# First attention of layer two: first queries between the last latent tiles, query pieces sent by pairs of heads, rotary products ahead of a tile's norm

## What was changed

For turn 0, W moves behind latent tile 3 and the first four query blocks behind the latent projections from step 6 on; the latents take the banks `turned` and `out`, so `aux` is free for them. The first two blocks are rotated ahead of a tile's norm. `stage` has four slots, one for each kind of block. A rotary block is sent in two halves, one for each pair of heads, and the second halves go behind the third block; a round waits for the pieces of its own pair only. On SyncE's queue all pieces of a turn now go ahead of `load_outputs(i)` and `load_queries(i + 1)`. VectorE's later functions are moved up in the file unchanged, and the old loops over the latents go.

```diff
     PV_STEPS = 3
-    AFTER = 2
     SCALE = float(1.0 / np.sqrt(np.float32(HD + ROT)))
 
     KINDS = 4
     BLOCKS = BATCH * KINDS
-    SLOTS = 3
+    SLOTS = 4
     DEEP, BEHIND = 3, 2
     OF_KIND = (2, 3, 0, 1)
-    SPREADS = (G, G, 2, 2)
+    HALF_SPREADS = 2
     early, late = {}, {}
     for i in range(TURNS):
-        for u in range(BLOCKS):
+        for u in range(0 if i >= 1 else KINDS, BLOCKS):
             early[PER * i - 12 + 2 * u] = [("C", i, u)]
         for t in range(TILES):
             late[PER * i + 15 + 2 * t] = [("E", i, t)]
-        late[PER * i - 14] = [("W", i, 0), ("W", i, 1)]
+        if i >= 1:
+            late[PER * i - 14] = [("W", i, 0), ("W", i, 1)]
         late[PER * i + 14] = [("G", i, 0), ("G", i, 1)]
-    FIRST, LAST = min(late), max(late)
-    order = [f for r in range(FIRST, LAST + 1) for f in early.get(r, []) + late.get(r, [])]
+    FIRST, LAST = min(early), max(late)
+    TURN_LATENTS, WEIGHTS_AT, QUERIES_AT = 2, 3, 6
+    order = [("W", 0, 0), ("W", 0, 1)] + [("C", 0, u) for u in range(KINDS)] + [
+        f for r in range(FIRST, LAST + 1) for f in early.get(r, []) + late.get(r, [])]
     FILL = {f: at for at, f in enumerate(order)}
 
     def place(r):
@@ -2353,13 +2355,13 @@
         pr, qt = divmod(rest, QT)
         return i, b, pr, qt, r // QT
 
-    def spread_until(block):
-
-        return sum(16 * SPREADS[x % KINDS] for x in range(block % SLOTS, block + 1, SLOTS))
-
-    def last_in_slot(block, slot):
-
-        return block - (block - slot) % SLOTS
+    def pieces(kind, pr):
+
+        return range(2 * pr, 2 * pr + 2) if kind < 2 else range(2) if kind - 2 == pr else ()
+
+    def spread_until(i, b):
+
+        return 16 * HALF_SPREADS * (BATCH * i + b + 1)
 
...
-        part_a, part_b = by_cos[:, :, 0:ROT], by_sin[:, :, 0:ROT]
+        part_a, part_b = n.sb("part_a", [P, 2, ROT]), n.sb("part_b", [P, 2, ROT])
         stage = n.sb("stage", [P, SLOTS, 2, SEQ], F32R)
...
-        s_spread = [n.sem(f"spread{i}") for i in range(SLOTS)]
+        s_spread = [[n.sem(f"spread_{half}{kind}") for kind in range(KINDS)] for half in ("first", "second")]
...
+        def latent_bank(t):
+            return (turned, out)[t % 2][:, :, :].rearrange("p t q -> p (t q)")[:, 0:NA]
...
-            def spread_out(i, u):
-                b, kind = divmod(u, KINDS)
-                block = BLOCKS * i + u
-                sp.wait_ge(s_qhi, block + 1)
-                pairs = BATCH * i + b
+            def wait_piece(i, b, kind):
+                sp.wait_ge(s_qhi, BLOCKS * i + KINDS * b + kind + 1)
                 if kind < 2:
-                    sp.wait_ge(s_rotlo, 2 * pairs + kind + 1)
+                    sp.wait_ge(s_rotlo, 2 * (BATCH * i + b) + kind + 1)
                 else:
-                    sp.wait_ge(s_latlo, 2 * pairs + kind - 1)
+                    sp.wait_ge(s_latlo, 2 * (BATCH * i + b) + kind - 1)
+
+            def spread_out(i, b, kind, pr):
+                into, done_by = qT[:, :, :, bass.ts(b, SEQ)].bitcast(F32), s_spread[pr][kind]
+                of = stage[:, kind, :, :].bitcast(F32)
+                for j in pieces(kind, pr):
+                    if kind < 2:
+                        rows = slice(LAT + 32 * kind, LAT + 32 * kind + 32)
+                        sp.dma_start(into[rows, :, j, :], of[32 * j:32 * j + 32, :, :]).then_inc(done_by, 16)
+                    else:
+                        sp.dma_start(into[0:LAT, :, 2 * pr + j, :],
+                                     of[LAT * j:LAT * (j + 1), :, :]).then_inc(done_by, 16)
+
+            def spread_all(i, b):
                 if i >= 1:
                     sp.wait_ge(s_scores, PER * (i - 1) + PAIRS * QT * (b + 1))
-                into, done_by = qT[:, :, :, bass.ts(b, SEQ)].bitcast(F32), s_spread[block % SLOTS]
-                of = stage[:, block % SLOTS, :, :].bitcast(F32)
-                if kind < 2:
-                    rows = slice(LAT + 32 * kind, LAT + 32 * kind + 32)
-                    for j in range(G):
-                        sp.dma_start(into[rows, :, j, :], of[32 * j:32 * j + 32, :, :]).then_inc(done_by, 16)
-                else:
-                    for e in range(2):
-                        sp.dma_start(into[0:LAT, :, 2 * (kind - 2) + e, :],
-                                     of[LAT * e:LAT * (e + 1), :, :]).then_inc(done_by, 16)
+                for kind in range(3):
+                    wait_piece(i, b, kind)
+                    spread_out(i, b, kind, 0)
+                spread_out(i, b, 0, 1)
+                spread_out(i, b, 1, 1)
+                wait_piece(i, b, 3)
+                spread_out(i, b, 3, 1)
 
             load_queries(0)
-            load_outputs(0)
             for i in range(TURNS):
+                for b in range(BATCH):
+                    spread_all(i, b)
+                load_outputs(i)
                 if i + 1 < TURNS:
                     load_queries(i + 1)
-                for u in range(KINDS):
-                    spread_out(i, u)
-                if i >= 1:
-                    load_outputs(i)
-                for u in range(KINDS, BLOCKS):
-                    spread_out(i, u)
...
+            for t in range(TILES):
+                add_key(t)
+            add_rotated(0, 0)
+            rotated_lo(0, 0)
...
-                act.activation(lat_tok[:, t, :], aux[t % 2][:, 0:NA], ACT.Copy).then_inc(s_acopy, 1)
+                act.activation(lat_tok[:, t, :], latent_bank(t), ACT.Copy).then_inc(s_acopy, 1)
...
             def slot_free(block):
                 if block >= SLOTS:
-                    act.wait_ge(s_spread[block % SLOTS], spread_until(block - SLOTS))
+                    i, u = divmod(block - SLOTS, BLOCKS)
+                    b, kind = divmod(u, KINDS)
+                    for pr in range(PAIRS):
+                        if len(pieces(kind, pr)) > 0:
+                            act.wait_ge(s_spread[pr][kind], spread_until(i, b))
...
-            act.wait_ge(s_scale, 1)
+            for t in range(TILES + TURN_LATENTS):
+                if t < TILES:
+                    mean_squares(t)
+                if t >= TURN_LATENTS:
+                    transposed_hi(t - TURN_LATENTS)
+                if t == WEIGHTS_AT:
+                    act.wait_ge(s_scale, 1)
+                    rotary_weights_hi(0)
+                    for k in range(2):
+                        absorbed_weights_hi(0, k)
+            rotated_hi(0, 0)
+            latent_hi(0, 2)
+            latent_hi(0, 3)
...
+            for t in range(TILES + TURN_LATENTS):
+                if t >= QUERIES_AT + 1 and t < QUERIES_AT + 3:
+                    rotate(0, t - QUERIES_AT - 1)
                 if t < TILES:
                     dve.wait_ge(s_acopy, t + 1)
...
+                if t >= TURN_LATENTS:
+                    transposed_lo(t - TURN_LATENTS)
+                if t == WEIGHTS_AT:
+                    rotary_weights_lo(0)
+                    for k in range(2):
+                        absorbed_weights_lo(0, k)
+            latent_lo(0, 2)
+            latent_lo(0, 3)
...
-                    last = mm3(pe, aux[t % 2][:, 0:NA], pair(m.xnT_hi, m.xnT_lo, slice(None), k, bass.ts(t, P)),
+                    last = mm3(pe, latent_bank(t), pair(m.xnT_hi, m.xnT_lo, slice(None), k, bass.ts(t, P)),
...
+                if i == 0 and kind == 0:
+                    pe.wait_ge(s_llo, 2 * QT * (b + 1))
...
-                if pr == 0 and qt == 0:
-                    for slot in range(SLOTS):
-                        pe.wait_ge(s_spread[slot], spread_until(last_in_slot(BLOCKS * i + KINDS * (b + 1) - 1, slot)))
+                if qt == 0:
+                    for kind in range(KINDS):
+                        if len(pieces(kind, pr)) > 0:
+                            pe.wait_ge(s_spread[pr][kind], spread_until(i, b))
...
+            for t in range(TILES + TURN_LATENTS):
+                if t < TILES:
+                    project_latents(t)
+                if t >= TURN_LATENTS:
+                    turn_latents(t - TURN_LATENTS)
+                if t == WEIGHTS_AT:
+                    for k in range(2):
+                        absorb_weights(0, k)
+                if t >= QUERIES_AT:
+                    project_queries(0, t - QUERIES_AT)
+            pe.wait_ge(s_llo, 2 * TILES)
```

More of the change, by code:

```diff
@@ L2503, in _, with add_key @@
             pool.tensor_scalar(q_scale[:, :], q_norm[:, :], SCALE, None, ALU.mult).then_inc(s_scale, 1)
-            for t in range(TILES):
+            def add_key(t):
                 pool.wait_ge(s_krot, 3 * t + 3)
@@ L2562, in transposed_hi @@
                 act.activation(latT_hi[:, 0:3, bass.ts(t, P)], turned_at(t), ACT.Copy).then_inc(s_lhi, 1)
[L2564 to L2568, removed]
             def copy_second(r):
@@ L2677, in transposed_lo @@
                                   ALU.subtract).then_inc(s_llo, 1)
[L2679 to L2692, removed]
             def maximum(r):
@@ L2754, in output_lo @@
```

(15 more changed lines are left out.)

## What the kernel has to compute

```python
q = _rms_norm(x @ wq_a.T, q_norm_w) @ wq_b.T          # 192 query latents, 32 heads of 128 + 64
q_nope, q_pe = (q[..., :QK_NOPE], q[..., QK_NOPE:])
q_pe = _apply_rope(q_pe, cos[None, :, None, :], sin[None, :, None, :])
kv = x @ wkv_a.T
kv_c, k_pe = (kv[..., :KV_LORA], kv[..., KV_LORA:])   # 64 latents, 64 rotary
k_pe = _apply_rope(k_pe, cos[None, :, :], sin[None, :, :])
kv_up = _rms_norm(kv_c, kv_norm_w) @ wkv_b.T
...
scores = (jnp.einsum('bshd,bthd->bhst', q_nope, k_nope) + jnp.einsum('bshd,btd->bhst', q_pe, k_pe)) * scale
scores = jnp.where(causal[None, None], scores, jnp.finfo(scores.dtype).min)
probs = jax.nn.softmax(scores, axis=-1)
out = jnp.einsum('bhst,bthd->bshd', probs, v).reshape(b, s, NH * V_DIM)
return out @ wo.T
```

## Baseline

| | before |
|---|---|
| median of 3 runs (lowest to highest) | 2263.75 us (2261.89 to 2265.6) |
| the profiled execution's own time | 2262.22 us |
| its span in the profile | 2259.0 us |
| busy: PE, DVE, ACT, POOL | 92%, 62%, 52%, 37% |
| mean granted clock of TensorE | 0.954 |

### Profiler output for the unedited kernel

One profiled execution on the slowest core, in us unless ns is written; L12 is line 12 of the kernel. 1 busy time (PEld: TensorE's weight loads), 2 busy tenths in 40 slices (PEclk: granted clock), 3 DMA queues, 4 the chain that ended last, 5 costly groups with the idle time before them and its releaser, 6 DMA issues. The chain is left out here.

```text
span 2259.0 us, 33216 instructions
## 1 busy us (share of the span) xinstructions
PE 2068.7 (92%) x11536; PEld 1480.2 (66%) x11536; DVE 1391.4 (62%) x2513; ACT 1164.2 (52%) x2691; POOL 828.4 (37%) x1000
## 2 busy tenths in 40 slices
PE   5999987999999999999988689999999985899988
PEld 3333355777888888888766567777777674754457
DVE  5888564535666666666646456666666565567756
ACT  4677543245655655655534455555555433335553
POOL 0000100235545545545430145554455313537611
PEclk8999978999999999999999799999999986989999
DMA  3000012671112021021011334433443102743301
GB/s 117 1 1 1 5 71 78 186 242 38 33 53 66 24 62 56 30 66 47 20 38 49 106 92 112 111 90 99 113 96 88 37 24 69 183 80 73 71 24 38
DMA packets 95538, 157.68 MB, mean 70 GB/s; under 512 B 11967, under 2 KB 33471, under 8 KB 93198
## 3 DMA queue, kind: packets, MB, share of 16 engines
q1 hardware_dynamic: 85774, 134.19, 21.1%
q0 software_dynamic: 9600, 21.38, 3.7%
HBM read 90.51 MB, written 31.46 MB: 54 GB/s over the span
## 5 line engine op out<-in xcount | busy, mean ns | idle before, releaser
L2528 POOL TENSOR_TENSOR attn1a_probs<-attn1a_probs,attn1a_recip 128x128 f32<-128x128 f32 (+3 forms) x256 | 178.9, 720 | 232.7 <-DVE attn1a_recip L2711 232.0
L1889 POOL TENSOR_TENSOR attn0b_probs<-attn0b_probs,attn0b_recip 128x128 f32<-128x128 f32 (+3 forms) x256 | 196.0, 787 | 185.3 <-DVE attn0b_recip L2133 185.2
L2584 ACT ACTIVATE attn1a_probs<-attn1a_scores,attn1a_negmax 128x128 f32<-128x128 f32 (+3 forms) x256 | 132.7, 523 | 174.0 <-DVE attn1a_negmax L2697 172.8
L1993 ACT ACTIVATE attn0b_probs<-attn0b_scores,attn0b_negmax 128x128 f32<-128x128 f32 (+3 forms) x256 | 132.8, 524 | 122.4 <-DVE attn0b_negmax L2126 121.8
L1440 DVE TENSOR_REDUCE attn0a_negmax<-attn0a_by_query 128x2 f32<-128x1024 f32 x128 | 151.9, 1219 | 10.2 <-PE attn0a_by_query L1557 10.2
L2697 DVE TENSOR_REDUCE attn1a_negmax<-attn1a_scores 128x2 f32<-128x256 f32 (+3 forms) x128 | 105.4, 824 | 70.0 <-PE attn1a_scores L2886 70.0
L1882 POOL TENSOR_TENSOR attn0b_q_cos<-attn0b_q_cos,attn0b_q_swap 128x512 f32<-128x512 f32 x64 | 84.2, 1315 | 159.6 <-DVE attn0b_q_swap L2115 159.6
L2001 ACT ACTIVATE attn0b_probsT_hi<-attn0b_turned 128x256 fp32r<-128x256 f32 (+3 forms) x128 | 90.1, 704 | 88.5 <-PE attn0b_turned L2277 86.9
L2126 DVE TENSOR_REDUCE attn0b_negmax<-attn0b_scores 128x2 f32<-128x256 f32 (+3 forms) x128 | 105.0, 820 | 46.9 <-PE attn0b_scores L2266 46.9
L2898 PE MATMUL attn1a_turned<-ident_f,attn1a_probs 128*128 128x128 f32 x640 | 115.6, 279 | 8.8 <-DVE attn1a_probsT L2705 7.4
L2112 DVE TENSOR_TENSOR attn0b_q_cos<-attn0b_aux,attn0b_cos_q 128x512 f32<-128x512 f32 x60 | 41.5, 692 | 115.9 <-ACT attn0b_q_swap L2014 115.9
(11 more groups left out here) (516 smaller groups left out, 6217.9 us busy)
## 6 DMA issues: line engine op xcount, KB each, us to landing
pre<-in_b_o SPq DMA_DIRECT2D x16, 1024.0 KB, 5.4
attn1a_qT<-attn1a_stage SPq DMA_DIRECT2D x128, 128.0 KB, 2.4
attn1a_qT<-attn1a_stage SPq DMA_DIRECT2D x64, 256.0 KB, 3.8
attn0b_vals<-attn0b_v_out SPq DMA_DIRECT2D x16, 512.0 KB, 4.0
attn0b_keys<-attn0b_part SPq DMA_DIRECT2D x32, 256.0 KB, 4.2
pre<-in_b_q SPq DMA_DIRECT2D x8, 1024.0 KB, 7.7
attn0b_kT<-attn0b_keys SPq DMA_DIRECT2D x64, 128.0 KB, 2.8
pre<-in_b_kv SPq DMA_DIRECT2D x5, 1024.0 KB, 6.4
```

What stands on the lines that cost most here:

```text
L1889: pool.tensor_tensor(x, x, recip[:, r % DEEP, e:e + 1].broadcast_to([P, (qt + 1) * P]), ALU.mult).then_inc(s_scaled, 1)
L1993: act.activation(probs[:, r % DEEP, e, 0:width], scores[r % 2][:, e, 0:width], ACT.Exp, bias=negmax[:, r % 2, e:e + 1], accum_out=sums[:, ...
L2528: pool.tensor_tensor(x, x, recip[:, r % DEEP, e:e + 1].broadcast_to([P, (qt + 1) * P]), ALU.mult).then_inc(s_scaled, 1)
L2584: act.activation(probs[:, r % DEEP, e, 0:width], scores[r % 2][:, e, 0:width], ACT.Exp, bias=negmax[:, r % 2, e:e + 1], accum_out=sums[:, ...
```

## Forecast, written ahead of the run

TensorE was taken to bound the rounds and latency the attention's start. Seven turns at 13 us (11 wait, 2 lower clock) make 91 us, less 11 at the start: 80 us slower, 2342 us, 8 in 10 between 2310 and 2366.

## Timing with the edit

New time over old: 1.0424, so slower.

The changed kernel took 2358.7 us (median; 2357.45 to 2362.08) against 2262.88 us: slower by 95.8 us, ratio 1.0424 with a 95% interval of 1.041 to 1.0439. The profiled execution's span is 2355.4 us, the mean granted clock 0.938.

What follows compares the result with a forecast made beforehand.

Steps and rivals of the forecast that it cites:

- a wait put into TensorE's list is paid in full: Layer two's first attention, 1345 to 1810 us: TensorE, busy 460.36 of 465.00 us, bounds the rounds, so added waits count fully.
- the start gains 10 to 12 us: Start of layer two's first attention: latency bounds the 28 us before the first scores; the change takes away 10 to 12 us.
- three sources for the gain: At that start: W and four query blocks between latent tiles, a fourth slot, first scores needing half the rotary pieces.
- each wait is 11 us: At W in each of seven turns: next turn's query weights, queued behind pieces and output weights, land 11 us late.
- the two transfer times named for it: On the weight queue: 1024 KB of output weights take 5.0 us; 512 KB of the 896 KB query weights take 4.7 us.
- the lower clock behind each wait costs 2 us: After each wait TensorE runs at the lower level, 0.63 against 0.40 us for the same product; 2 us allowed.
- The sum: Whole kernel: 13 us in each of seven turns, 91 us, less 11 at the start: slower by 80 us.
- The other way that the time might have ended: At W: seven loads land before TensorE arrives, only the start's gain counts, about 2252 us; faster by over 0.2%: 0.04.

## Afterwards

### Why the prediction was right in its mechanism, and where a size was off

The main cause: the next turn's query weights are now loaded too late. W, the two products that fold the key weights into them, cannot start without them. Their load was moved behind all query pieces of the turn (the finished query blocks that are sent to their heads' places) and behind the output weights on the one queue, and the last of these pieces comes from a query block that TensorE makes in the same round as W. So W waits for the load in each of the first seven turns, 91.8 us in all (0 before). With that one load put back ahead of the pieces the changed kernel took 2252.4 us instead of 2358.7; with the new order alone in the old kernel it took 2370.0 us.

- **That a wait put into TensorE's list is paid in full.** Right. TensorE was busy 460.36 of 465.00 us in the later rounds of the kernel before, and nothing caught up later: a turn went from 63.18 to 78.75 us, 15.57 us, of which the wait is 13.07 us (0.15 us before).
- **That the start gains 10 to 12 us.** Right. The first scores start 11.35 us earlier, and with the late load taken away the whole kernel was 11.9 us faster than before. The prediction named three sources for the gain and priced none of them, so this bears out the total alone.
- **That each wait is 11 us.** The mechanism was right, the size was not: 13.1 us. This is the term of the sum that was too small. The query weights were put at landing some 8.5 us after the queue is done with the pieces, although the two transfer times named for it, 5.0 and 4.7 us, make 9.7 us one after the other, with 512 KB still unpriced. From there to the last landing it took 10.3 us (1376.42 to 1386.7): 2.8 us until the last of the five loads is issued, and then 7.5 us instead of the 4.5 us that the same 256 KB took without 1152 KB ahead. With the query weights ahead of the output weights the landing took 4.5 us again, the wait 9.2 us and the kernel 2334.6 us. The Trainium skill, "DMA: Bandwidth & Descriptors", section "Queues, rings and completion order", says that each DMA engine takes the descriptors of one queue in ring order; the traces agree, with 7.5 against 4.5 us for the same load behind and ahead of the same bytes.
- **That the lower clock behind each wait costs 2 us.** Right in kind, a quarter too small: 15.57 - 13.07 + 0.15 = 2.65 us. W, sixteen products, took 1390.18 - 1386.74 = 3.44 us at a granted clock of 0.50; before, it took 2.04 us (1368.85 to 1371.05, less the wait of 0.16 us) at 1.00; the scores behind W took 2.71 us against 1.48 us. The Trainium skill, "TensorE: Matmul & The Clock Gate", Part 1, has an idle array at 1.2 GHz and a busy one at 2.4 GHz; the trace agrees, with 0.50 and then 1.00 behind the wait.
- **The sum.** Predicted 80 us slower, measured 95.8. With the measured terms: 91.8 of waits, 7 x 2.65 = 18.6 of lower clock, less 11.35 at the start and 2.3 that W waited in the seven turns before (1.36 and six times 0.15 to 0.16): 96.8 us, 1 us more than measured. Of the 16 us that were missing, the wait's size, 2.1 us a turn, is worth 15, and the lower clock 4.6; the earlier waits of W and the start, left out or put a little low, take 2.7 back.

The other way that the time might have ended, near 2252 us if the loads landed ahead of W, is what the kernel does once the load is put back: 2252.4 us.

What stays open: how the start's 11.35 us divide among the first queries between latent tiles, the fourth slot and the halves. In one execution with the load put back and each rotary block sent for both pairs of heads at once, instead of first for the pair that is needed first, the first scores came 2.65 us later, counted from the first W, and the next W 1.9 us later. This suggests that sending by pairs holds about 2 us, but a single execution does not show it as a timed difference; the other parts were not tried one by one.

### What to carry to other kernels

On a queue that issues in program order, as SyncE's does here, a load stands behind every wait of what is ahead of it: when transfers are reordered, look for each load at the latest thing that must happen before its issue, and set that against the round of its first reader. A load needed a turn later goes ahead of the transfers that wait for this turn's work, as soon as its buffer is free; the Trainium skill, "DMA: Bandwidth & Descriptors", section "Rules for kernel authors", puts it as issuing early and waiting late, and here that order was worth 106 us (2358.7 against 2252.4 us). A change that helps the first turn should be read once more at the steady turns, which pay its cost seven times.

### What the runs showed of the hardware

- The landing time of a load depends on what else is issued around it on the same queue: 256 KB took 4.5 us with the 640 KB of the other query weights ahead, and 7.5 us with 1152 KB more; the 1024 KB of output weights went from 5.0 us, issued with only 128 KB in the 13 us ahead of them and nothing in the 5 us behind, to 7.3 us between the last query pieces and the query weights. For the output weights these runs do not part what stands ahead from what stands behind.
- Issuing takes time of its own: the last of the five loads of a turn was issued 2.8 us after the first, at 0.43 to 0.98 us each, and TensorE waited 13.1 us for them.
- Behind a wait of 13 us the granted clock stayed at 0.50 through W and the next scores, and a 128x512 product took 0.63 us; each wait cost 2.65 us over its own length.
